# An attention kernel: single-step loads from half 22, the last scores masked by VectorE, the last product of one batch

**Profile.** How to read it: one execution, slowest core, us unless ns; L and a number is a source line. 1 busy time by engine, 2 the same in 40 slices (tenths; PEclk the granted TensorE clock), 3 DMA queues, 4 the chain that set the end, 5 groups by cost and what they waited for, 6 DMA issues and landing times.

```text
span 270.0 us, 13034 instructions
## 1 busy us (share of the span) xinstructions
PE 230.1 (85%) x5876; PEld 160.9 (60%) x5876; DVE 233.8 (87%) x145; ACT 90.2 (33%) x267; POOL 84.2 (31%) x165
## 2 busy tenths in 40 slices
PE   4779498889949899888988989888988999889995
PEld 3355276666626566656755666556755666666664
DVE  6769498999939999999999999999999999999861
ACT  4431322324340343434323243434324243433321
POOL 9011033051510515151432415151431415151510
PEclk9999799999997999999999999999999999999999
DMA  7999999999999999999999999999999999999800
GB/s 235 410 431 422 422 422 420 428 431 423 448 423 425 429 432 436 436 429 432 425 436 425 425 432 432 432 440 429 432 426 413 425 415 432 424 431 424 338 6 12
DMA packets 8506, 107.91 MB, mean 400 GB/s; under 512 B 944, under 2 KB 1584, under 8 KB 3120
## 3 DMA queue, kind: packets, MB, share of 16 engines
q1 hardware_dynamic: 8208, 107.22, 93.8%
q10 hardware_dynamic: 288, 0.55, 0.6%
HBM read 107.24 MB, written 0.52 MB: 399 GB/s over the span
## 4 chain that ended last, share of the span: by engine, by line
issue 51%; POOL 26%; PE 8%; ACT 6%; DMA 3%; POOLq 2%; DVE 1%; ACTq 1%; SPq 0%
POOL sums L222 7%; POOL att L215 7%; POOL sums L226 5%; PE ps_at L486 5%; ACT w_all L276 3%; DMA hist<-history 3%; POOL sums L228 3%; ACT msk_f L269 2%; POOL att L213 2%; POOL sums L230 2%; PE ps_score L438 2%; POOL msk_rest L205 1%; PE ps_c L446 1%; DVE turned L356 1%; PE ps_c L471 1%
## 5 line engine op out<-in xcount | busy, mean ns | idle before, releaser
L384 DVE STREAM_TRANSPOSE turned<-hist 128x3072 f32<-128x3072 f32 x62 | 206.8, 3335 | 0.0
L438 PE MATMUL ps_score<-hist,g_cols 128*32 128x200 f32 x2048 | 102.9, 341 | 16.2 <-SPq L151 9.2
L446 PE MATMUL ps_c<-turned,w_all 128*32 128x256 f32 x1536 | 97.7, 386 | 1.4 <-ACT w_all L276 1.3
L438 PEld LDWEIGHTS ps_score<-hist,g_cols 128*32 128x32 f32 x2048 | 68.6, 111 | 38.0 <-SPq L151 8.8
L446 PEld LDWEIGHTS ps_c<-turned,w_all 128*32 128x32 f32 x1536 | 51.5, 112 | 32.6 <-ACT w_all L276 6.4
L276 ACT ACTIVATE w_all<-ps_at 32x224 f32<-32x224 f32 x126 | 44.1, 350 | 32.6 <-PE ps_at L486 31.5
L283 ACT COPY raw<-ps_score 128x200 f32<-128x200 f32 x32 | 10.5, 327 | 123.6 <-PE ps_score L438 123.6
L213 POOL TENSOR_TENSOR att<-raw,msk_rest 128x32 f32<-128x32 f32 x32 | 8.0, 251 | 120.4 <-ACT raw L283 120.4
L352 DVE STREAM_TRANSPOSE turned_rest<-hist 128x128 f32<-128x128 f32 x64 | 18.7, 293 | 23.7 <-SPq L151 12.9
L486 PE MATMUL ps_at<-const,att 128*32 128x32 f32 x1792 | 22.5, 199 | 15.2 <-POOL att L215 14.4
L486 PEld LDWEIGHTS ps_at<-const,att 128*32 128x32 f32 x1792 | 18.9, 110 | 22.0 <-POOL att L215 21.3
(11 more groups left out here) (53 smaller groups left out, 78.3 us busy)
## 6 DMA issues: line engine op xcount, KB each, us to landing
hist<-history SPq DMA_DIRECT2D x18, 3200.0 KB, 15.1
hist<-history SPq DMA_DIRECT2D x23, 1600.0 KB, 15.3
hist<-history SPq DMA_DIRECT2D x10, 800.0 KB, 16.4
msk<-mask SPq DMA_DIRECT2D x1, 1500.0 KB, 12.2
tgt_t<-target_t ACTq DMA_DIRECT2D x1, 448.0 KB, 4.0
out<-tgt_t SPq DMA_DIRECT2D x1, 448.0 KB, 4.0
w_s<-weights SPq DMA_DIRECT2D x1, 128.0 KB, 2.4
msk<-mask SPq DMA_DIRECT2D x1, 100.0 KB, 11.3
```

What stands on the lines that cost most here:

```text
L384: nc.vector.transpose(turned[:, s].rearrange("p n j c -> p n (j c)"), hist[:, p * STEPS + s].rearrange("p r t l -> p (r t) l")[:, :, 0:MAI ...
L438: op = nc.tensor.matmul(ps_score[u][t * COLS:(t + 1) * COLS, 0:L], g_cols[:, p, t, s * PAIRS + r, :], hist[:, p * STEPS + s, r, t], start= ...
L446: nc.tensor.matmul(ps_c[u][t * COLS:(t + 1) * COLS, 0:CU], w_all[:, u, j, t].rearrange("p g r -> p (g r)"), turned[:, 2 * u:2 * u + 2, bas ...
```

**Old kernel.**

| | before |
|---|---|
| time, median of 3 | 271.34 us (270.59 to 271.95) |
| profiled execution, its own time | 271.76 us |
| its span | 270.0 us |
| VectorE busy | 233.8 us (87%) |
| TensorE busy | 230.1 us (85%) |
| ScalarE, GpSimd busy | 90.2 us, 84.2 us |
| HBM read | 107.24 MB, 399 GB/s over the span |
| granted TensorE clock, mean | 0.987 |
| VectorE begins the last step (L352, L356) | 256.83 us |
| scores of the last half end on TensorE, copied by ScalarE from | 259.28 us |
| the sums of the last half's two steps (L471) begin | 262.19 and 263.95 us |
| VectorE's transpose ahead of the second (L356) | 262.12 us, takes 1.78 us |
| last product (L512), last addition (L390) | 0.71 us, 0.29 us |
| last store issued (L187) | 267.91 us |

**Task.**

```python
# target (2048, 64), history (2048, 200, 64), mask (2048, 1, 200), all W of float32
Q = target_item @ W_q
K = einsum('bld,da->bla', history_sequence, W_k)
V = einsum('bld,da->bla', history_sequence, W_v)
scores = einsum('ba,bla->bl', Q, K) / 128 ** 0.5
attention = relu(scores * mask[:, 0, :])
out = einsum('bl,bla->ba', attention, V) @ W_o + target_item
```

**Patch.** The switch back to single-step loads moves from half 26 to half 22. For the second half of the last window VectorE multiplies the scores by the mask straight from their PSUM bank (`attend_last`), in place of ScalarE's copy and GpSimd's two multiplications; it does so inside its last step, whose transpose is now cut in three (pairs 0 and 1, pair 2, pair 3), with the relu of the weights between the last two. The last product of two windows becomes two products of one window each: that of window 14 stands before the sums of the last half, that of window 15 at the end, into another bank, and each has an addition of its own. GpSimd's last window stands behind its loop instead of in it.

```diff
--- before.py
+++ after.py
@@ -26,7 +26,7 @@
 
 STEP = TILES * PAIRS * L
 
-FIRST_PAIR, FIRST_SINGLE = 8, 26
+FIRST_PAIR, FIRST_SINGLE = 8, 22
 HALF = P // 2
 FIRST = 2 * HALF
 REMAIN = (B // 2 - FIRST) // 2
@@ -183,7 +183,7 @@
                     load_half(half)
             sp.wait_ge(out_ready, WINDOWS // 2 - 1)
             sp.dma_start(out[:, 0:B // 2 - P], tgt_t[:, 0:B // 2 - P]).then_inc(out_stored, 16)
-            sp.wait_ge(out_ready, WINDOWS // 2)
+            sp.wait_ge(out_ready, WINDOWS // 2 + 1)
             sp.dma_start(out[:, B // 2 - P:], tgt_t[:, B // 2 - P:]).then_inc(out_stored, 16)
             sp.wait_ge(out_stored, 32)
 
@@ -237,14 +237,17 @@
                 spread_rest(w)
                 attend(w, 0)
                 pick_sums(w - 1)
-                attend(w, 1)
+                if not isinstance(w, int):
+                    attend(w, 1)
 
             pool.wait_ge(const_loaded, 16)
             spread_rest(0)
             attend(0, 0)
             attend(0, 1)
-            with pool.Fori(1, WINDOWS) as w:
+            with pool.Fori(1, WINDOWS - 1) as w:
                 window(w)
+
+            window(WINDOWS - 1)
 
         @block.scalar
         def _(act):
@@ -306,7 +309,9 @@
                 read_scores(w, 0)
                 read_sums(w - 1, 1)
                 place_weights(w, 0)
-                read_scores(w, 1)
+
+                if not last:
+                    read_scores(w, 1)
                 read_sums(w, 0)
                 read_csum(w - 1, 1 - p)
 
@@ -351,13 +356,19 @@
             def turn_rest(p, s):
                 return nc.vector.transpose(turned_rest[:, s], hist[:, p * STEPS + s, :, :, MAIN:L].rearrange("p r t l -> p t r l"))
 
-            def turn_part(p, s, h):
-                n = 2 * TILES
-                return nc.vector.transpose(turned[:, s, h * n:(h + 1) * n].rearrange("p n j c -> p n (j c)"),
-                                           hist[:, p * STEPS + s, 2 * h:2 * h + 2].rearrange("p r t l -> p (r t) l")[:, :, 0:MAIN])
-
-            def w_last(k, p, s):
-                return isinstance(k, int) and k == WINDOWS // 2 - 1 and p == 1 and s == STEPS - 1
+            def turn_pairs(p, s, first, end):
+                return nc.vector.transpose(turned[:, s, first * TILES:end * TILES].rearrange("p n j c -> p n (j c)"),
+                                           hist[:, p * STEPS + s, first:end].rearrange("p r t l -> p (r t) l")[:, :, 0:MAIN])
+
+            def attend_last():
+                dve.wait_ge(scored, WINDOWS * STEPS)
+                dve.wait_ge(msk_rest_made, WINDOWS)
+
+                dve.wait_ge(at_done, 2 * WINDOWS - 1)
+                rest = ps_score[1][:, MAIN:L].rearrange("p (o l) -> p o l", o=1).broadcast_to([P, PAIRS, REST])
+                nc.vector.tensor_tensor(att[:, L:L + SQ].rearrange("p (o l) -> p o l", l=REST), rest,
+                                        msk_rest[:].rearrange("p (o l) -> p o l", l=REST), ALU.mult)
+                nc.vector.tensor_tensor(att[:, 0:L], ps_score[1][:, 0:L], msk_f[:], ALU.mult).then_inc(att_ready, 1)
 
             def place_last_weights():
 
@@ -376,27 +387,42 @@
 
                 ge(dve, ctx_done, 2 * w + s // 2)
                 turn_rest(p, s)
-                if w_last(k, p, s):
-                    turn_part(p, s, 0)
-                    place_last_weights()
-                    turn_part(p, s, 1).then_inc(turned_done, 1)
-                else:
-                    nc.vector.transpose(turned[:, s].rearrange("p n j c -> p n (j c)"),
-                                        hist[:, p * STEPS + s].rearrange("p r t l -> p (r t) l")[:, :, 0:MAIN]).then_inc(turned_done, 1)
+                turn_pairs(p, s, 0, PAIRS).then_inc(turned_done, 1)
+
+            def turn_last():
+
+                k, p, s = WINDOWS // 2 - 1, 1, STEPS - 1
+                dve.wait_ge(half_loaded, (k + 1) * 16)
+                dve.wait_ge(ctx_done, 2 * (WINDOWS - 1) + 1)
+                turn_pairs(p, s, 0, 2)
+                dve.wait_ge(loaded[p][s], (k + 1) * 16)
+                turn_rest(p, s)
+                attend_last()
+                turn_pairs(p, s, 2, 3)
+                place_last_weights()
+                turn_pairs(p, s, 3, 4).then_inc(turned_done, 1)
 
             def add_target(pair):
                 dve.wait_ge(product_done, pair + 2)
                 at = slice(pair * P, (pair + 1) * P) if isinstance(pair, int) else bass.ds(pair * P, P)
                 nc.vector.tensor_tensor(tgt_t[:, at], ps_out[:, 0:P], tgt_t[:, at], ALU.add).then_inc(out_ready, 1)
 
+            def add_last_target(w, ps):
+
+                dve.wait_ge(product_done, w - WINDOWS // 2 + 3)
+                at = slice(w * HALF, (w + 1) * HALF)
+                nc.vector.tensor_tensor(tgt_t[:, at], ps[:, 0:HALF], tgt_t[:, at], ALU.add).then_inc(out_ready, 1)
+
             def window(k, p):
                 for s in range(STEPS):
                     if isinstance(k, int) and k == 0 and p == 0 and s == 0:
 
                         for h, arrived in ((0, first_loaded), (1, loaded[0][0])):
                             dve.wait_ge(arrived, 16)
-                            turn_part(0, 0, h)
+                            turn_pairs(0, 0, 2 * h, 2 * h + 2)
                         turn_rest(0, 0).then_inc(turned_done, 1)
+                    elif isinstance(k, int) and k == WINDOWS // 2 - 1 and p == 1 and s == STEPS - 1:
+                        turn_last()
                     else:
                         turn(k, p, s)
                     if p == 1 and s == 1 and (not isinstance(k, int) or k >= 1):
@@ -417,7 +443,8 @@
                     window(k, p)
             window(WINDOWS // 2 - 1, 0)
             window(WINDOWS // 2 - 1, 1)
-            add_target(WINDOWS // 2 - 1)
+            add_last_target(WINDOWS - 2, ps_out)
+            add_last_target(WINDOWS - 1, ps_m)
 
         @block.tensor
         def _(pe):
@@ -511,6 +538,14 @@
                 for h in range(2):
                     op = nc.tensor.matmul(ps_out[:, 0:P], m_out[:, h].rearrange("c u o -> c (u o)"),
                                           csum_t[:].rearrange("c w (m h r) -> c (w m) h r", h=2, r=8)[:, :, h, :],
+                                          start=(h == 0), stop=(h == 1))
+                op.then_inc(product_done, 1)
+
+            def last_product(w, ps):
+                pe.wait_ge(csum_read, w + 2)
+                for h in range(2):
+                    op = nc.tensor.matmul(ps[:, 0:HALF], m_out[:, h].rearrange("c u o -> c (u o)"),
+                                          csum_t[:, w % 2].rearrange("c (m h r) -> c m h r", h=2, r=8)[:, :, h, :],
                                           start=(h == 0), stop=(h == 1))
                 op.then_inc(product_done, 1)
 
@@ -566,6 +601,8 @@
             pe.wait_ge(sums_read, 2 * last + 3)
             for i in range(2):
                 turn_sums(0, i)
+
+            last_product(last - 1, ps_out)
             pe.wait_ge(w_placed, last * 2 + 3)
             pe.wait_ge(last_placed, 1)
             for i in range(2):
@@ -574,7 +611,7 @@
                 pe.wait_ge(last_sums_read, i + 1)
                 last_turn = turn_sums(1, i)
             last_turn.then_inc(csum_done, 1)
-            product(last // 2)
+            last_product(last, ps_m)
 
 
 def constants():
```

**Estimate beforehand.** From half 22 two limits compete: paired loads at 7.60 us a half and a TensorE, ScalarE and GpSimd loop at 7.29. Switch 1.2 us plus tail 0.4 gives 1.6 us off: 269.7 us, range 268.6 to 270.8.

**Effect.** The edit hardly moved the run time (-0.48%).

The changed kernel took 270.13 us, median of 5 runs (269.46 to 270.41), beside 271.13 us for the kernel before on the same chip (5 runs, 270.59 to 271.95). The ratio is 0.9952 with a 95% interval of 0.9933 to 0.997: 0.5% faster, 1.3 us by the ratio, 0.8 to 1.8 us by its interval. The profiled execution took 270.41 us, with a span of 268.3 us; that of before had 271.76 and 270.0.

What follows compares the result with a forecast made beforehand.

Steps and rivals of the forecast that it cites:

- the lead over the loads: VectorE's last step: last load in at about 255.1 us, step begun at 256.83, so about 1.7 us of lead remain.
- the earlier return to single-step loads: Halves 22 to 25: four more halves in single steps run at the engines' loop pace, 1.2 us off the path.
- the loop's pace: Loop of TensorE, ScalarE and GpSimd: successive weight turns 7.29 us apart in single steps, against 7.60 a half in pairs.
- loads slower by 0.4: Loads at 426 GB/s in single steps against 430 in pairs: about 0.09 us a half, 0.4 us over four.
- The slower case: Single steps arrive at 416 GB/s, 7.88 us a half; half 31 lands near 258.4, time 272.8 us; chance of slower 0.05.
- The tail: End of the kernel, masking on VectorE and split last product: worth about 0.4 us.
- The bound: Last half's weight turn: at most 0.44 us earlier than 260.55, as TensorE turns the picked sums until 260.11.
- The early product: Other batch's product before the last sums: estimated 0.5 us against 0.71 at full width; sums start near 262.2 as before.
- the gap ahead of the second step: Before the last sums' second half: a 0.24 us gap comes back, no longer waiting for a 1.78 us transpose.
- The last product and addition: Kernel's end: the last product, half as wide, and its addition give perhaps 0.2 us.

**Why the prediction was right.**

The forecast was 269.7 us with a range of 268.6 to 270.8, faster as the likeliest outcome; the changed kernel took 270.13 us where the kernel before took 271.13 beside it, ratio 0.9952 (0.9933 to 0.997). Below, a half is 3200 KB of the history, in two steps of 1600 KB; the switch is the return from one transfer a half to one a step; the turn of a half is the group of TensorE matmuls that turns that half's attention weights; half 31 is the last, and places are told as distances from such a turn.

The forecast took 1.6 us off 271.34, a ratio of 0.994, which lies inside the measured interval; the trace has 1.57 us less to the last store. The two parts and their causes came out as forecast, but one step did not: the lead over the loads was read wrongly.

**The main cause: the earlier return to single-step loads, at half 22 in place of 26, 1.1 us.** While halves come in pairs of steps, the engines may start on a half only when all of it is in, and they follow the loads at 7.60 us a half. In single steps they start when the first step is in, half a transfer earlier; that gives them a lead of nearly a step (TensorE's is 3.27 us at half 22, a step takes 3.84), and until the loads have caught up they run at the pace of their own loop of TensorE, ScalarE and GpSimd. The forecast put that at 4 x (7.60 - 7.29) = 1.2 us. The traces have 30.40 us before and 29.28 us after for the four halves, 1.12. The step that was a little off is the loop's pace: 7.29 holds for three halves of four and the fourth takes 7.41 (200.88 to 208.29 us), so the mean is 7.32. The trace of before had that too: its four turns from 223.98 to 253.26 us are 29.28 us apart, and 7.29 was read from the last pair alone. With the switch alone moved, the kernel took 270.42 us where before took 271.48, and its last store was issued 1.09 us earlier against the turn of half 21. That is the larger of the two parts; with only the rest of the change the time was 271.04 us, 0.44 us less by the trace.

**The lead, which was misread.** The forecast had the last load in at about 255.1 us before, so that VectorE, which begins the last step at 256.83, had 1.7 us of lead; that lead was to cover the 1.2 us and loads slower by 0.4, barely. The last load landed at 256.39, so VectorE's lead was 0.4 us, and with the switch moved it was used up: the loads came 0.45 us later, as forecast, and VectorE waits 0.23 to 0.28 us for each of five steps between 233.77 and 249.12 us. With the switch alone moved it waits 0.34 us for the last step too and begins it 70.61 us after the turn of half 21, before 70.54: no earlier at all. By the forecast's own reasoning that should have cost most of the gain; yet that kernel's last store came 1.09 us earlier, so VectorE's start of the last step is not what binds.

What counts is when TensorE scores the last half. Its first step landed at 252.52 us before and was scored from 253.74, 1.2 us of lead; in the changed kernel it landed at 252.94 and was scored from 252.98 after a wait of 0.26 us, and the sums behind it still started 1.11 us earlier (254.37 against 255.48), since they wait for ScalarE's weights. So the conclusion, that the lead just covers the change, came true, but by another engine's lead than the forecast counted, and that is luck.

With the switch at half 18 the lead did run out: steps then arrive every 3.84 us, 7.68 a half, and the last store was issued 0.30 us later than with the switch at 22, by the trace. 0.08 us a half more in single steps than in pairs, four times, is that 0.3 (the forecast's 0.09 is 0.07 by its own rates of 430 and 426 GB/s).

**The slower case.** It was to come from single steps at 416 GB/s, with half 31 landing at 258.4 us. That sum does not come out of its own figures: ten halves at 7.88 us in place of 7.60 add 2.8 us to 255.1, which is 257.9. And the rate showed only around the switch (418 GB/s between 175 and 190 us), with 422 to 428 GB/s behind it; the last load landed at 256.84 us.

**The tail, 0.4 us forecast, 0.44 to 0.47 measured.** The turn of the last half's weights could come 0.44 us earlier at most, said the forecast, as TensorE is busy until then; it came 6.79 us after the one before it instead of 7.29, 0.50 earlier. The bound was 0.06 us too tight: the turn begins at 258.94 us, just before the modelled end, 259.00, of the turn of the picked sums. The early product was sized at 0.5 us and measured 0.58 to the next sums (260.54 to 261.12); as forecast it ate the masking's gain, and the sums of the last half began 8.97 us after the turn of half 30, before 8.93. What came back is the gap ahead of the second step, forecast at 0.24 and measured at 0.32 us from the turn of half 30 (10.69 to 10.37), since the last piece of the transpose, cut to 0.98 us, is done a microsecond before it is wanted. The last product and addition were sized at 0.2 us and gave 0.11 (0.71 to 0.66, 0.29 to 0.23). So the sum of 0.4 came out with one term too small and one too large.

The last product is four weight loads, each with its matmul; the loads take 0.52 us in all at either width, and half the columns save 0.05 us. The Trainium skill, in TensorE: Matmul & The Clock Gate, Back-to-back issue gap, says that in a stream of weight loads and matmuls both set the spacing; as far as four pieces can show it the trace agrees, with 0.52 us of weight loads in 0.71 and in 0.66 us of matmuls.

That GpSimd's mask needed a copy by ScalarE ahead of it is what the masking on VectorE removes: 0.33 us of copy and 0.25 and 0.61 us of masks on two engines became 0.15 and 0.35 us on one. The Trainium skill, GPSIMD Engine Reference, Specifications, states that GpSimd has no access to PSUM; the traces agree as far as they show GpSimd reading the copy in SBUF only.

**What the forecast left unsaid.** The early product costs 0.54 us on the path and brings back 0.11, so the change holds a part that loses. With one product of both batches at the end, and all else of the change kept, the kernel took 269.59 us, ratio 0.9929, and it issued its last store 13.75 us after the turn of half 30 where the changed kernel needs 14.19 and the kernel before 14.65.

Every fourth half takes 7.41 us instead of 7.29, and in it TensorE stands still ahead of its scores for 0.30 us in which it waits for nothing that the profile shows (at 231.15 us in the changed kernel). It happens once per turn of TensorE's loop over two windows, at its start; in the two runs where one such standstill took 0.41 or 0.42 us, that half took 7.52. That the loop's jump back costs it is likely, but no run shows it.

One thing stays open. The masking was not run without the cut of the transpose, so the 0.90 us that the tail gains with one product at the end (14.65 to 13.75) belong to both together.

**What to carry to other kernels.**

Where loads bind, a finer grain of arrival gives the engines a lead once; place the change of grain so that the lead is just used up at the end, and read that from the waits for loads in the last halves: none means it could come earlier, long ones on the bounding engine mean it came too early. When the hops between engines are taken out of a tail and the chain of waits lies on one engine, an instruction put on that engine ahead of the last result costs its full time, also one that was moved forward to be out of the way (here 0.54 us). Halving the columns of a small matmul need not save much: here 0.05 of 0.71 us. And read the end of the loads from the landing of the last one, not from the mean rate of a slice: here the two differ by 1.3 us.

**What the runs showed of the hardware.**

A half in two transfers of 1600 KB arrived every 7.68 us with the loads binding, in one of 3200 KB every 7.60: about 1% between sizes that are both large. VectorE multiplied 128x200 fp32 scores from PSUM by a mask in SBUF in 0.35 us, where GpSimd took 0.61 from SBUF. Four pieces of the product with 64 columns took 0.66 us, with 128 columns 0.71.
